# Group norm normalised in place, layer norm moved to the end of a tile, and a late cast split in two, in an adaLN block kernel

**Profiler page.** One profiled execution on the slowest core, in us unless ns is written; L12 is line 12 of the kernel. 1 busy time (PEld: TensorE's weight loads), 2 busy tenths in 40 slices (PEclk: granted clock), 3 DMA queues, 4 the chain that ended last, 5 costly groups with the idle time before them and its releaser, 6 DMA issues.

```text
span 2766.9 us, 37373 instructions
## 1 busy us (share of the span) xinstructions
PE 2568.7 (93%) x14432; PEld 1435.4 (52%) x14432; DVE 1759.5 (64%) x2211; ACT 1106.9 (40%) x1602; POOL 1096.8 (40%) x748
## 2 busy tenths in 40 slices
PE   6998988988886899999999999999999999999998
PEld 2344434434433364665646556465564655646556
DVE  7776666557745576576656757657665674755645
ACT  3234434434324435344343533534344253343432
POOL 0114454456875533422523523342352243333323
PEclk9999999999998999999999999999999999999999
DMA  7232233233233432532342343253234334324321
GB/s 260 107 122 103 90 122 144 88 124 114 99 115 121 179 137 94 185 111 90 103 183 94 111 168 107 94 184 112 86 102 175 100 108 174 118 84 151 108 93 67
DMA packets 100042, 340.78 MB, mean 123 GB/s; under 512 B 7188, under 2 KB 22804, under 8 KB 92568
## 3 DMA queue, kind: packets, MB, share of 16 engines
q1 hardware_dynamic: 99544, 337.84, 34.6%
q0 software_dynamic: 320, 0.53, 0.1%
HBM read 282.74 MB, written 55.60 MB: 122 GB/s over the span
## 4 chain that ended last, share of the span: by engine, by line
PE 68%; POOL 8%; issue 6%; DVE 5%; DMA 3%; ACT 3%; DVEq 0%; POOLq 0%; ACTq 0%
PE bank L1612 12%; PE bank L1616 12%; PE bank L1614 12%; PE bank L1686 7%; PE bank L1688 7%; PE bank L1689 7%; DMA arena<-w_scratch 3%; PE bank L1456 2%; PE bank L1457 2%; PE bank L1458 2%; POOL arena L689 2%; DVE arena L1046 2%; PE bank L1464 1%; POOL arena L638 1%; ACT arena L752 1%
## 5 line engine op out<-in xcount | busy, mean ns | idle before, releaser
L1612 PE MATMUL bank<-arena 128*128 128x512 f16 x1792 | 680.9, 380 | 27.9 <-DVE arena L1241 10.2
L1614 PE MATMUL bank<-arena 128*128 128x512 f16 x1792 | 680.8, 380 | 0.0
L1616 PE MATMUL bank<-arena 128*128 128x512 f16 x1792 | 680.5, 380 | 0.0
L752 ACT ACTIVATE arena<-bank 128x512 f32<-128x512 f32 (+1 forms) x486 | 288.3, 596 | 900.4 <-PE bank L1616 714.4
L1686 PE MATMUL bank<-arena 128*128 128x256 f16 x1792 | 495.2, 276 | 29.7 <-issue 29.7
L1688 PE MATMUL bank<-arena 128*128 128x256 f16 x1792 | 495.1, 276 | 0.0
L1689 PE MATMUL bank<-arena 128*128 128x256 f16 x1792 | 494.9, 276 | 0.0
L752 ACT ACTIVATE arena<-arena 128x512 f16<-128x512 f32 (+4 forms) x392 | 356.4, 950 | 203.9 <-POOL arena L723 59.1
L1456 PE MATMUL bank<-arena 128*128 128x512 f16 x768 | 302.3, 394 | 68.1 <-ACT arena L752 41.7
L718 POOL TENSOR_TENSOR arena<-arena 128x512 f32<-128x512 f32 x64 | 95.1, 1487 | 650.4 <-DVE arena L1359 451.2
L1457 PE MATMUL bank<-arena 128*128 128x512 f16 x768 | 301.4, 392 | 0.0
(11 more groups left out here) (152 smaller groups left out, 3709.4 us busy)
## 6 DMA issues: line engine op xcount, KB each, us to landing
arena<-w_scratch SPq DMA_DIRECT2D x128, 896.0 KB, 4.6
arena<-w_scratch SPq DMA_DIRECT2D x112, 512.0 KB, 3.3
arena<-x SPq DMA_DIRECT2D x32, 1024.0 KB, 5.2
arena<-x_scratch SPq DMA_DIRECT2D x32, 1024.0 KB, 7.2
x_scratch<-arena SPq DMA_DIRECT2D x16, 1024.0 KB, 3.9
out<-arena SPq DMA_DIRECT2D x16, 1024.0 KB, 6.0
w_scratch<-arena SPq DMA_DIRECT2D x8, 1792.0 KB, 7.0
arena<-w SPq DMA_DIRECT2D x8, 1024.0 KB, 7.6
```

The source lines that it names most:

```text
L752: return nc.scalar.activation(dst, src, ACT.Copy, scale=scale)
L1612: nc.tensor.matmul(psum[:, :], buf[:, kk, 2 * w, :], hop[:, h, 2 * kk, :], start=(first and kk == 0), stop=False, skip_group_check=True)
L1614: nc.tensor.matmul(psum[:, :], buf[:, kk, 2 * w, :], hop[:, h, 2 * kk + 1, :], start=False, stop=False, skip_group_check=True)
L1616: end = nc.tensor.matmul(psum[:, :], buf[:, kk, 2 * w + 1, :], hop[:, h, 2 * kk, :], start=False, stop=(last and kk == 1), skip_group_chec ...
```

**Old kernel.**

| | before |
|---|---|
| median of 3 runs | 2764.84 us (2758.64 to 2767.54) |
| profiled execution, its own time | 2768.68 us |
| its span in the trace | 2766.9 us |
| TensorE (PE) busy | 2568.7 us, 93% |
| VectorE (DVE) busy | 1759.5 us, 64% |
| ScalarE (ACT) busy | 1106.9 us, 40% |
| GpSimd (POOL) busy | 1096.8 us, 40% |
| chain of work that ended last | PE 68%, POOL 8%, issue 6%, DVE 5%, DMA 3%, ACT 3% |

**Computes.**

```python
mod = (silu(c) @ w_mod) -> sa, ca, ga, sb, cb, gb        # per sequence; |ga|, |gb| kept at 0.25 or more
h = layernorm(x) * (1 + ca) + sa
r = sigmoid(h @ Wr.T); k = h @ Wk.T; v = h @ Wv.T
d = sigmoid(decay); scale = d ** position
state = cumsum(k * v / clip(scale, 1e-10), over tokens) * scale
o = r * state
n = (o - mean(o)) * rsqrt(var(o) + eps) * gn_weight + gn_bias   # one mean, one variance per sequence
x = x + ga * (n @ Wo.T)
h = layernorm(x) * (1 + cb) + sb
x = x + gb * (fwht(silu(h @ W1.T) * (h @ W3.T)) @ W2.T)         # fwht: Walsh-Hadamard transform over H
```

**Patch.**

- `h_tmp` has four buffers instead of two, so `modulate1` writes a chunk without waiting for VectorE's low half of the chunk two before it.
- `normalise_batch` (ScalarE) writes the high half to `n_t` and the float32 value back over its own row of `slots`; `n_tmp` with its two buffers and the wait for VectorE's low half is gone. GpSimd waits for `n_done` before it overwrites a row of `slots`.
- Layer norm statistics, the power on GpSimd and the normalisation of tile n+2 stand at the end of tile n; they stood at the start of tile n+1.
- In the first tile of a sequence the normalisation of the group norm and its low halves stand behind chunk 2 instead of chunk 1.
- In b=1 and 2 the second weight cast (`high_w13_sums`) of a tile goes behind `normalise_batch` of the next tile, except at the last tile; GpSimd's fetch of the gathered statistics goes behind `combine_w13`.
- In phase 2, `high_h` is split: the cast of the four sums (`high_h_sums`) comes after the two copies of the running sums that release the fifth group of down products.

```diff
--- before.py
+++ after.py
@@ -90,7 +90,7 @@
         state = place(56, [P, KC, T])
         r_buf = place(64, [P, KC, T])
         kv_buf = place(72, [P, 2, T])
-        h_tmp = place(80, [P, 2, T])
+        h_tmp = place(76, [P, KC, T])
         stage_a = place(86, [P, 2048])
         stage_b = place(94, [P, 2048])
         stage_t = place(102, [P, 2048])
...
@@ -526,11 +525,19 @@
             pool.wait_ge(peaks_done, 1)
             nc.gpsimd.partition_all_reduce(peak, peaks, P, RMAX).then_inc(peak_all, 1)
 
-            def gather_statistics(b):
+            def power1(n):
+
+                pool.wait_ge(ln_var, n + 1)
+                nc.gpsimd.tensor_tensor(rstd, var_eps, neg_half, ALU.pow).then_inc(ln_rstd, 1)
+
+            def send_statistics(b):
 
                 pool.wait_ge(gn_mv_done, b + 1)
                 pool.sem_inc(passed, 1)
                 pool.dma_start(gn_dram, gn_mv).then_inc(gn_out, 16)
+
+            def gather_statistics(b):
+
                 pool.wait_ge(gn_out, 16 * (b + 1))
                 pool.sem_inc(passed, 1)
                 pool.dma_start(gn_rows.rearrange("p q s -> p (q s)"),
@@ -643,9 +650,8 @@
                     n = b * TPB + t
                     if qkv:
 
-                        if not (last and t == TPB - 1):
-                            pool.wait_ge(ln_var, n + 2)
-                            nc.gpsimd.tensor_tensor(rstd, var_eps, neg_half, ALU.pow).then_inc(ln_rstd, 1)
+                        if prep == "max" and t == 0:
+                            power1(1)
                         if prep == "max" and t == TPB - 1:
                             pool.wait_ge(block_peak, 3 * KC + 2)
                             nc.gpsimd.partition_all_reduce(later_peak, later_own, P, RMAX).then_inc(later_all, 1)
@@ -658,7 +664,7 @@
 
                             pool.wait_ge(r_read, KC * n + c + 1)
                             pool.wait_ge(state_done, KC * n + c + 1)
-                            pool.wait_ge(n_read, KC * n + c + 1)
+                            pool.wait_ge(n_done, KC * n + c + 1)
                             if wo:
                                 pool.wait_ge(out_stat, KC * (n - TPB) + c + 1)
                             nc.gpsimd.tensor_tensor(slots[:, KC * t + c, :], state[:, c, :], r_buf[:, c, :], ALU.mult
@@ -668,12 +674,18 @@
                                 nc.gpsimd.partition_all_reduce(peak_o, peaks_o, P, RMAX).then_inc(peak_all, 1)
                             if prep == "w2" and c > 0 and not (c == KC - 1 and t == TPB - 1):
                                 butterflies(t, c - 1)
+                        if not (last and t >= TPB - 2):
+                            power1(n + 2)
                         if t == TPB - 1:
-                            gather_statistics(b)
+                            send_statistics(b)
+                            if prep != "w13":
+                                gather_statistics(b)
                             if prep == "w2":
                                 butterflies(t, 2)
                     if prep == "w13":
                         combine_w13(n)
+                        if t == TPB - 1:
+                            gather_statistics(b)
                     if last and t == TPB - 1:
                         batch_coefficients(b)
                         butterflies(t, 3)
@@ -756,10 +768,10 @@
                 for c in chunks:
                     act.wait_ge(t1_ready, KC * n + c + 1)
 
-                    if not (isinstance(n, int) and KC * n + c < 2):
-                        act.wait_ge(h1_done, KC * n + c - 1)
+                    if not (isinstance(n, int) and n == 0):
+                        act.wait_ge(h1_done, KC * (n - 1) + c + 1)
                     act.sem_inc(passed, 1)
-                    nc.scalar.activation(h_tmp[:, c % 2, :], ps[c][:, :], ACT.Identity, scale=coef(ln_a, norm, b, c),
+                    nc.scalar.activation(h_tmp[:, c, :], ps[c][:, :], ACT.Identity, scale=coef(ln_a, norm, b, c),
                                          bias=coef(ln_b, norm, b, c)).then_inc(h1_hi, 1)
                     nc.scalar.activation(h_next[:, c, 0:T], ps[c][:, :], ACT.Identity, scale=coef(ln_a, norm, b, c),
                                          bias=coef(ln_b, norm, b, c)).then_inc(h1_read, 1)
@@ -776,12 +788,20 @@
 
             def high_h(st, kk):
 
+                high_h_blocks(st, kk)
+                high_h_sums(st, kk)
+
+            def high_h_blocks(st, kk):
+
                 done = 2 * st + kk
                 if st > 0:
                     act.wait_ge(p3_ready, HC * st)
                 act.wait_ge(h2_read, KC * (done + 1))
                 copy(hop[:, 0:3, 2 * kk, :], h_sum[:, 0:3]).then_inc(h2_hi, 1)
-                act.wait_ge(h2_sum, 4 * (done + 1))
+
+            def high_h_sums(st, kk):
+
+                act.wait_ge(h2_sum, 4 * (2 * st + kk + 1))
                 copy(hop[:, 3:7, 2 * kk, :], h_sum[:, 3:7]).then_inc(h2_hi, 1)
 
             act.wait_ge(cols_in, 32)
@@ -836,16 +856,21 @@
 
                 for c in range(KC):
                     act.wait_ge(gn_done, b)
-                    act.wait_ge(n_done, KC * n + c - 1)
-                    nc.scalar.activation(n_tmp[:, c % 2, :], slots[:, KC * t + c, :], ACT.Identity,
-                                         scale=gn_a[:, c:c + 1], bias=gn_b[:, c:c + 1]).then_inc(n_hi, 1)
                     if c < KC - 1:
                         act.wait_ge(n_used, (KC - 1) * (n - 1) + c + 1)
                     else:
                         act.wait_ge(wo_ready, TC * n)
                     act.sem_inc(passed, 1)
                     nc.scalar.activation(n_t[:, c, 0:T], slots[:, KC * t + c, :], ACT.Identity,
+                                         scale=gn_a[:, c:c + 1], bias=gn_b[:, c:c + 1]).then_inc(n_hi, 1)
+                    nc.scalar.activation(slots[:, KC * t + c, :], slots[:, KC * t + c, :], ACT.Identity,
                                          scale=gn_a[:, c:c + 1], bias=gn_b[:, c:c + 1]).then_inc(n_read, 1)
+
+            def high_w13_sums(n):
+
+                act.wait_ge(comb, 4 * (n - TPB + 1))
+                halves = stage_h.rearrange("p (m i l w) -> p l i m w", m=4, i=7, l=2)
+                copy(halves[:, 0, 3:7], column_blocks(stage_b, slice(0, 4))).then_inc(prep_hi, 1)
 
             def phase1(b, qkv, wo, prep, last=False):
                 for t in range(TPB):
@@ -865,6 +890,8 @@
                         continue
                     if wo and t > 0:
                         normalise_batch(b, t, n)
+                        if prep == "w13":
+                            high_w13_sums(n - 1)
                     for c in range(KC):
                         g = KC * n + c
 
@@ -887,7 +914,7 @@
                             high_t(t - 1)
                         if c == 1 and prep == "max" and t == 0:
                             weight_high(3)
-                        if c == 1 and wo and t == 0:
+                        if c == 2 and wo and t == 0:
 
                             normalise_batch(b, t, n)
                     if prep == "max" and t == 0:
@@ -901,8 +928,8 @@
                         act.wait_ge(prep_out, 16 * n)
                         halves = stage_h.rearrange("p (m i l w) -> p l i m w", m=4, i=7, l=2)
                         copy(halves[:, 0, 0:3], column_blocks(stage_a, slice(0, 3))).then_inc(prep_hi, 1)
-                        act.wait_ge(comb, 4 * (n - TPB + 1))
-                        copy(halves[:, 0, 3:7], column_blocks(stage_b, slice(0, 4))).then_inc(prep_hi, 1)
+                        if t == TPB - 1:
+                            high_w13_sums(n)
 
             phase1(0, True, False, "max")
             with act.Fori(1, 3) as b:
@@ -1006,10 +1033,12 @@
                         for j in range(2, KC):
                             modulate2(st + 1, 1, j, 1 + 2 * (j % 2))
                     if half == 1 and more:
-                        high_h(st + 1, 1)
+                        high_h_blocks(st + 1, 1)
                     for tp in range(2):
                         act.wait_ge(q6_ready, 2 * hb + tp + 1)
                         copy(up1[tp], chain_b[tp][:, :]).then_inc(v2_copied, 1)
+                    if half == 1 and more:
+                        high_h_sums(st + 1, 1)
                     for tp in range(2):
                         act.wait_ge(q7_ready, 2 * hb + tp + 1)
                         copy(u3_b[tp], chain_b[tp][:, :]).then_inc(v3_copied, 1)
...
@@ -1224,7 +1253,7 @@
                     else:
                         dve.wait_ge(wo_ready, TC * n)
                     dve.wait_ge(n_read, KC * n + c + 1)
-                    low_half(n_t[:, c, :], n_tmp[:, c % 2, :]).then_inc(n_done, 1)
+                    low_half(n_t[:, c, :], slots[:, KC * t + c, :]).then_inc(n_done, 1)
 
             def layer_norm2(st, u):
 
@@ -1246,17 +1275,17 @@
                     n = b * TPB + t
                     if prep == "max" and t == TPB - 1:
                         block_maxima()
```

(33 more changed lines are left out.)

**After the run.** New time over old: 0.974, so faster.

| | before | after |
|---|---|---|
| median | 2766.19 us, 4 runs (2758.64 to 2774.13) | 2694.1 us, 4 runs (2693.15 to 2695.59) |
| ratio, 95% interval | | 0.974 (0.9711 to 0.9768) |
| span in the trace | 2766.9 us | 2692.4 us |
| first hidden product, the end of phase 1 | 916.34 us | 890.15 us |
| phase 2 from there to the end | 1850.6 us | 1802.2 us |

The kernel is faster by 72 us. The two traces differ by 74.5 us, of which 26.2 us lie in phase 1 and 48.4 us in phase 2.

A forecast was written before the change was run, and what follows sets the result against it. TensorE was taken to set the pace in both phases, so its stops counted; savings of 45 + 56 + 7 = 108 us gave 2657 us, range 2625 to 2705 us, 95% faster by over 0.3%.

The forecast's parts named there:

- The phase 2 step: Phase 2 down products: copies ahead of ScalarE's cast remove seven stops of 4.2 us and 2.5 us each at half clock; 45 us.
- the phase 1 term: Phase 1, 190 to 610 us: TensorE's stops for ScalarE and VectorE, 41 us, plus 28 us half clock; four fifths taken, 56 us.
- The 28 us of half clock: Phase 1: some 5 us at half clock behind each of some eleven stops, about 2.5 us each.
- The step on b=3: Phase 1, first tile of the sequence b=3: the change should give another 7 us; GpSimd's butterflies there stay.
- the very danger that the forecast gave for a slower kernel: Layer norm at tile end delays VectorE's reading; GpSimd falls behind, 4 us in each of twelve later tiles: 2800 us; slower 3%.

**Why the forecast of 2657 us was 37 us too low, and its range still held.**

The forecast had three terms: 45 us in phase 2, 56 us from stops in phase 1 between 190 and 610 us, and 7 us at the start of the sequence b=3. The measured gain is 72 us, 2766.2 to 2694.1 us. The range, 2625 to 2705 us, held with 11 us to spare.

**The phase 2 step was right, and it is the main cause of the result.** It said that ScalarE's cast of the four sums, which waits for GpSimd, held back the two copies that release the down products, seven times 4.2 us, and that each stop cost about 2.5 us more at half clock. With that edit alone the kernel took 2720.7 us instead of 2767.2: 46.5 us. In the trace of the whole change phase 2 is 48.4 us shorter: PE is idle for 32.2 us less, and its matmuls are busy for 16.2 us less, 2.3 us a stop.

**The step that failed is the size of the phase 1 term.** It took 41 us of stops and 28 us of half clock and kept four fifths, 56 us, with a discount because VectorE's low halves "will still collide with GpSimd's". What came of it is 25.7 us: that much earlier TensorE reached the transposes in the last tile before b=3 (551.71 instead of 577.39 us). The mechanism was half right. The stops for ScalarE did vanish, 34.8 us in nine between 190 and 610 us, and with them ScalarE's own waits for VectorE's low halves in the group norm, 117.7 us in 15 in the kernel before. But six new stops, 25.4 us, came for VectorE's k*v product. It stands behind the four low halves of the group norm (float32 minus the float16 high half), and these took 10.67 us in a tile where GpSimd made the low halves of W1 and W3. With GpSimd's two operations cut to a few columns, which leaves out a part of the computation, they took 4.11 us, no stop for k*v was left, and the kernel took 2667.9 us, 26.2 us less. So the collision was named, and priced at a fifth of 69 us, 13 us, where it cost twice that.

The 28 us of half clock were too much as well. The forecast counted 2.5 us behind some eleven stops. Of the twelve stops in that stretch only seven were followed by half clock, at a granted clock of 0.50 to 0.68 over some 5 us; behind the other five, 1.3 to 3.35 us long, it was 1.00. By these windows, each taken as its length times the missing share of the clock, about 16 us were lost there, and about 10 us were lost again behind the six new stops (0.50 to 0.73 over 5.1 us); both sums are estimates. Why a stop of 3.35 us was followed by the full clock and one of 3.14 us was not stays open.

**The layer norm was credited with a gain that it did not bring.** The forecast said that low halves stood behind the layer norm and its power, and that doing these earlier would free them. With the layer norm put back at the start of a tile, and all other edits kept, the kernel took 2689.8 us, ratio 0.971 (0.9693 to 0.9727), against 0.974 (0.9711 to 0.9768) for the whole change: its new place gave nothing that can be measured. In both places k*v comes only after GpSimd's last large operation of the tile (0.5 and 3.5 us after it), so removing VectorE's own work ahead of it brought VectorE earlier to the same obstacle. What phase 1 gained came from its other edits: with the phase 2 edit alone the ratio is 0.9826 (0.9804 to 0.9848), with all but the layer norm's move 0.971, 31 us between the two medians. How much of these 31 us belongs to the group norm's rows written in place, to the four buffers of `h_tmp`, to the late weight cast or to the later group norm in a first tile was not taken apart.

**The step on b=3 came true and was then lost.** PE reached the transposes of its first tile 34.3 us earlier, 8.6 us more than the 25.7 us of the tile before. But GpSimd's butterflies (the additions and subtractions of the Hadamard transform), which the forecast left as they were, set the pace in this sequence: PE's wait for them grew from 20.3 to 33.3 us, and the 13.0 us were gone two tiles later. Part of that is the layer norm's new place, the very danger that the forecast gave for a slower kernel (VectorE's reading of the output products delayed, GpSimd falling behind): with the old place PE reached this sequence only 1.8 us later, the butterflies were ready up to 8.6 us earlier, and the wait was 23.2 us. It bit in b=3 and not in twelve tiles. Moving only the power ahead of the last butterflies changed nothing (2695.6 us), because VectorE's normalisation then ran beside the butterflies and took 5.96 us instead of 1.92. Behind this sequence the lead grew again, to 26.2 us at the end of phase 1; a stop of 3.9 us for ScalarE in the last output products is gone. The last stop in front of the output products of the last sequence stayed as foreseen (20.0 and 19.6 us).

On the collision, the Trainium skill (SBUF — State Buffer, "Who interferes with whom") says that a VectorE instruction with two SBUF inputs contends with a GpSimd instruction that reads SBUF, that tensor_scalar can contend as well (in a mode that uses both of VectorE's ports), and that the later one waits for the whole of the other. The traces here agree: the last low half, two SBUF inputs, ended 0.5 us after GpSimd's 4.51 us operation, and the normalisation, a tensor_scalar, took 5.96 us instead of 1.92 for its four operations beside the butterflies.

**What to carry to other kernels.**

In a fixed program order, look first for a long operation that waits for a third engine and stands ahead of a short copy which TensorE needs: exchanging the two gave 46.5 us here for a few lines. Before counting a stop as gained, find what the same engine would wait for next, and price VectorE's operations by their duration beside GpSimd's work, not by their duration alone. Where another engine sets the pace of a stage, as GpSimd did in b=3, time gained ahead of it within that stage only becomes a longer wait for it.

**What had not been expected of the hardware.**

- A chain of short VectorE operations beside long GpSimd ones can lose a whole GpSimd operation at each link: the third and fourth of four low halves lasted 3.58 and 4.55 us, each to 0.5 us after the end of a GpSimd operation (of 3.55 and 4.51 us), where the shortest low half is 0.68 us, and the four together took 10.67 us.
- GpSimd can pay too: where VectorE ran its low halves without a pause, GpSimd's four additions took 5.41 us and the first of its two large subtractions 3.55 us; with the layer norm at its old place they took 4.96 and 3.10 us. The second subtraction took 4.51 and 4.59 us, with low halves beside it in both kernels.
- After a stop of 3.14 us for k*v the first matmul still took 0.39 us, yet the granted clock of the next 5.1 us was 0.67; behind the longer stops of the kernel before, 4.0 to 5.0 us, it was 0.50 over 5 us, and behind one of 6.51 us in the kernel after 0.69 over 5.1 us. So a stop of that length can cost more than its length, but it need not: behind stops of 2.93 and 3.35 us in the kernel before the clock was 1.00 over 5.1 us.
